# Attention and product-key experts on one core: a new opening, 36 sums per head in place of 64, and six low halves in place of eight split by TensorE

### What does this kernel compute?

```python
x = x + xattn(layernorm(x), ctx_1024, w_q, w_k, w_v)          # causal softmax(q k^T / 16) v
h = layernorm(x)
xn = rmsnorm(h, norm_w)
q = (xn @ w_q.T).reshape(b, t, 8, 2, 128)
sim1, sim2 = q[..., 0, :] . keys[:, :, 0], q[..., 1, :] . keys[:, :, 1]    # 64 each, per head
s1, i1 = top_k(sim1, 8); s2, i2 = top_k(sim2, 8)
all_sc = s1[:, None] + s2[None, :]                            # 8 x 8 sums
fs, pk = top_k(all_sc, 8); fi = (i1 * 64 + i2)[pk]            # 8 experts per head
hidden = gelu(xn . expert_down[fi]) * relu(fs)
x = x + sum(hidden * expert_up[fi])
```

### What was edited?

Seven things. (1) TensorE gets products that nobody reads: of a zeroed tile in the opening, and of `down_t` in iteration 1. (2) The largest values and scales of the two expert matrices and of the keys are found in another order on VectorE, and for batch 1 the moments and normalisation move earlier. (3) The turning of `down` on TensorE is spread from slots 8, 11 and 13 over slots 7 to 13 and slot 4 of iteration 1. (4) `up` isn't copied and split through TensorE's banks in 16 steps but in 8: ScalarE writes the high half from the loaded data, GpSimd scales it in place and subtracts. (5) In iteration 1 the one-hot tiles are built up to a slot earlier, and the picks are turned after the attention's step. (6) Of the 8 x 8 sums of a head only the first row and four of each of the other seven are formed, 36, and the ranks are worked out from the place in that list. (7) Per batch TensorE and ScalarE make six low halves and VectorE ten, where it was eight and eight.

```diff
...
+    NSUM = K + (K - 1) * K // 2
...
-    UP_AT = {0: (0, 2), 1: (2, 4), 5: (4, 6), 6: (6, 8), 7: (8, 10), 8: (10, 12), 9: (12, 14), 10: (14, 16)}
+    UP_STEP = 4
+    NUP = NE // UP_STEP
     TURNED = 6
-    DOWN_AT = {8: (0, 1), 11: (1, 4), 13: (4, 8)}
+    DOWN_AT = {(0, 7): (0, 1), (0, 8): (1, 2), (0, 9): (2, 3), (0, 11): (3, 4), (0, 13): (4, 6), (1, 4): (6, 8)}
     HOT_AT = (6, 8, 9, 10, 11, 12, 13, 14)
+    HOT_FIRST = (6, 8, 9, 10, 11, 12, 12, 13)
     HBUF = 3
     LOW_LAG = 2
+    LOW_LEFT = (0, 2, 3, 4, 6, 13)
...
+            nc.gpsimd.memset(blank, 0.0).then_inc(blank_ready, 1)
...
-            nc.gpsimd.tensor_tensor(ident_up, ident[:], up_scale.to_broadcast([P, P]),
-                                    ALU.mult).then_inc(ident_up_ready, 1)
+            for u in range(NUP):
+                pool.wait_ge(up_hi_ready, u + 1)
+                nc.gpsimd.tensor_tensor(
+                    up_in[:, up_tiles(u), :], up_in[:, up_tiles(u), :],
+                    up_scale.unsqueeze(1).to_broadcast([P, UP_STEP, D]), ALU.mult).then_inc(up_scaled, 1)
+                pool.wait_ge(up_scaled, u + 1)
+                nc.gpsimd.tensor_tensor(up[:, up_tiles(u), 1, :], up_in[:, up_tiles(u), :], up[:, up_tiles(u), 0, :],
+                                        ALU.subtract).then_inc(up_lo_ready, 1)
...
-                    if lagged(stages, k, LOW_LAG) and n % 2 == 0:
+                    if lagged(stages, k, LOW_LAG) and k in LOW_LEFT:
...
-                    if it == 1:
-                        for u in pairs_at(k):
-                            act.wait_ge(up_copied, u + 1)
-                            nc.scalar.activation(up[:, 2 * u : 2 * u + 2, 0, :], pair_bank(u),
-                                                 ACT.Copy).then_inc(up_hi_ready, 1)
-                        for u in pairs_at(k - 1):
-                            act.wait_ge(up_left, u + 1)
-                            nc.scalar.activation(up[:, 2 * u : 2 * u + 2, 1, :], pair_bank(u),
-                                                 ACT.Copy).then_inc(up_lo_ready, 1)
+                    if it == 1 and k < NUP:
+                        if k == 0:
+                            act.wait_ge(up_scale_ready, 1)
+                        nc.scalar.activation(up[:, up_tiles(k), 0, :], up_in[:, up_tiles(k), :], ACT.Copy,
+                                             scale=up_scale).then_inc(up_hi_ready, 1)
...
             def keys():
-                down_largest(3)
                 dve.wait_ge(keys_raw_ready, 2 * ND)
                 nc.vector.tensor_reduce(key_max, flat(keys_raw), X, ALU.max,
                                         apply_absolute_value=True).then_inc(key_max_ready, 1)
-                down_scales()
                 dve.wait_ge(key_max_shared, 1)
                 st.link(ts(key_scale, key_scale, 1e-30, None, ALU.max))
                 power_of_two(key_exp, key_scale, st)
                 inverse(key_scale, key_exp, st)
                 st.link(ts(key_scale, key_scale, FULL, None, ALU.mult))
                 dve.sem_inc(key_scale_ready, 1)
-                up_largest(0)
+                z_low(0, 0)
+                x_normalise(1)
                 dve.wait_ge(keys_hi_ready, 1)
                 nc.vector.scalar_tensor_tensor(keys_q[:, 1], keys_raw, key_scale, keys_q[:, 0], ALU.mult,
                                                ALU.subtract).then_inc(keys_q_ready, 1)
+
+            def z_low(b, it):
+
+                dve.wait_ge(copied, copy_no(b, "z_hi"))
+                after(dve, h_filled, (it - 2) * NPAIR)
...
             def best_sums(b, pick):
                 after(dve, s_filled, b * NG)
-                pairs = [P, NT * NHEAD, K, K]
                 side = lambda s: top[:, s].rearrange("p t h k -> p (t h) k")
+                every = sums.rearrange("p t h a -> p (t h) a")
+                pick.add(nc.vector.tensor_tensor(
+                    every[:, :, 0:K], side(0)[:, :, 0:1].to_broadcast([P, NT * NHEAD, K]), side(1), ALU.add))
+                pairs = [P, NT * NHEAD, K - 1, K // 2]
                 pick.link(nc.vector.tensor_tensor(
-                    sums.rearrange("p t h (a b) -> p (t h) a b", a=K), side(0).unsqueeze(3).to_broadcast(pairs),
-                    side(1).unsqueeze(2).to_broadcast(pairs), ALU.add))
+                    every[:, :, K:].rearrange("p g (a b) -> p g a b", b=K // 2),
+                    side(0)[:, :, 1:].unsqueeze(3).to_broadcast(pairs),
+                    side(1)[:, :, 0 : K // 2].unsqueeze(2).to_broadcast(pairs), ALU.add))
                 settle(dve)
                 for t in range(NT):
                     for h in range(NHEAD):
...
             def find_ranks(pick):
                 at = best_at.rearrange("p t h k -> p (t h k)")
-                pick.add(ts(rank[:, 0], at, 3, None, ALU.logical_shift_right))
-                pick.add(ts(rank[:, 1], at, K - 1, None, ALU.bitwise_and))
+                row, rows = quarter[:, 0], quarter[:, 1]
+                pick.link(ts(row, at, 2, None, ALU.logical_shift_right))
+                pick.add(ts(rank[:, 0], row, -1.0, 0.0, ALU.add, ALU.max))
+                pick.link(nc.vector.scalar_tensor_tensor(rows, row, 2.0, row, ALU.is_ge, ALU.mult))
+                pick.add(nc.vector.scalar_tensor_tensor(rank[:, 1], rows, -4.0, at, ALU.mult, ALU.add))
...
-                    if lagged(stages, k, LOW_LAG) and k % 2:
+                    if lagged(stages, k, LOW_LAG) and k not in LOW_LEFT:
...
-                            if "following" in stages:
+                            if "following" in stages and it > 0:
...
-                    if "pick" in stages and k in HOT_AT:
-                        one_hot(HOT_AT.index(k), it - 1, hot)
+                    if "pick" in stages:
+                        for g in hot_groups(it, k):
+                            one_hot(g, it - 1, hot)
                     if "front" in stages:
-                        if k == 9:
-                            dve.wait_ge(copied, copy_no(b, "z_hi"))
-                            after(dve, h_filled, (it - 2) * NPAIR)
-                            nc.vector.scalar_tensor_tensor(
-                                flat(z16[:, it % 3, 1]), f_ps[1][:], Z_SCALE, flat(z16[:, it % 3, 0]), ALU.mult,
-                                ALU.subtract).then_inc(z_lo_ready, 1)
-                    if "following" in stages and k == 10:
+                        if it > 0 and k == 9:
+                            z_low(b, it)
+                    if "following" in stages and it > 0 and k == 10:
                         x_normalise(it + 1)
                     if "front" in stages:
-                        if it == 0 and k == 9:
-                            up_largest(1)
-                            up_largest(2)
                         if k in (12, 13):
                             search(0, k == 13, b)
                         if k in (14, 15):
...
                         down_largest(1)
                     if it == 0 and k == 3:
                         down_largest(2)
-                    if it == 0 and k == 12:
+                    if it == 0 and k == 5:
+                        x_moments(1, front)
+                        up_largest(0)
+                        down_largest(3)
+                    if it == 0 and k == 6:
+                        down_scales()
+                    if it == 0 and k == 10:
+                        up_largest(1)
+                    if it == 0 and k == 13:
+                        up_largest(2)
                         up_largest(3)
-                    if it == 0 and k == 14:
+                    if it == 0 and k == 15:
                         up_scales()
...
+            def stay_busy(count, into, of=blank):
+
+                for _ in range(count):
+                    mm(into[:], of[:, 0:P], of[:, 0:BANK], start=True, stop=True)
+
+            pe.wait_ge(blank_ready, 1)
+            stay_busy(8, bank[3])
             pe.wait_ge(attn_loaded, 16 * 2)
             pe.wait_ge(consts, 1)
             for w in range(2):
...
                         t = turn(bank[w][:, c * D + a * P : c * D + (a + 1) * P], attn_in[:, w, a, c * P : (c + 1) * P],
                                  ident[:])
             t.then_inc(attn_turned, 1)
+            stay_busy(5, bank[3])
             pe.wait_ge(attn_t_ready, 2)
             for a in range(ND):
                 for c in range(ND):
                     t = mm(bank[2][:, a * D : (a + 1) * D], attn_t[:, 0, c, a * P : (a + 1) * P], attn_t[:, 1, c, :],
                            start=(c == 0), stop=(c == ND - 1))
             t.then_inc(wqk_made, 1)
-            pe.wait_ge(wqk_ready, 1)
             def keys(k):
-
+                if k < 2:
+                    stay_busy(3, bank[0])
                 if k == 3:
                     pe.wait_ge(norm_loaded, 16)
                     for a in range(ND):
...
                         for g in range(NHEAD // 2):
```

(123 more changed lines are left out.)

### What did one profiled run look like?

The page is one execution under the profiler, slowest core; times in us unless marked ns, Lnnn a source line. Parts: engine busy times, 40 slices in busy tenths (PEclk is TensorE's granted clock), DMA queues, the critical chain, the costliest instruction groups (busy, mean ns, idle before and its releaser), DMA issues.

```text
span 1158.3 us, 38461 instructions
## 1 busy us (share of the span) xinstructions
PE 1116.5 (96%) x15946; PEld 915.5 (79%) x15946; DVE 1036.9 (90%) x3977; ACT 736.2 (64%) x1273; POOL 22.2 (2%) x25
## 2 busy tenths in 40 slices
PE   6788899999999999999999999999999999998998
PEld 4665678878788888878788887878888887876887
DVE  3787999999999999999999999999999999998833
ACT  2277666666666676666676676576666666664654
POOL 7000000000000000000000000000000000000000
PEclk9599899999999999999999999999999999998999
DMA  9300000000000010101000000000000000000000
GB/s 332 126 2 20 11 11 3 29 3 29 3 20 12 3 29 3 29 3 29 3 20 12 2 29 3 29 2 23 9 20 12 2 20 3 10 3 10 3 11 10
DMA packets 18462, 26.96 MB, mean 23 GB/s; under 512 B 1008, under 2 KB 17264, under 8 KB 17264
## 3 DMA queue, kind: packets, MB, share of 16 engines
q1 hardware_dynamic: 18288, 24.51, 6.5%
HBM read 20.32 MB, written 4.19 MB: 21 GB/s over the span
## 4 chain that ended last, share of the span: by engine, by line
PE 84%; DVE 10%; ACT 2%; issue 2%; POOL 1%; DMA 1%; SPq 0%; DVEq 0%; ACTq 0%; POOLq 0%
PE bank L1068 27%; PE bank L1049 18%; PE bank L1051 9%; PE bank L1102 9%; PE bank L1193 7%; PE bank L1074 2%; PE bank L1177 2%; PE bank L1148 2%; PE bank L1165 2%; PE bank L1129 2%; DVE top_at L717 2%; PE bank L1155 2%; DVE hot_a L811 1%; PE bank L1021 1%; PE bank L989 1%
## 5 line engine op out<-in xcount | busy, mean ns | idle before, releaser
L1068 PE MATMUL bank<-z,down_t 128*128 128x256 f16 x3072 | 380.9, 274 | 1.4 <-DVE w_lo L840 0.9
L1049 PE MATMUL bank<-up,w_hi 128*128 128x256 f16 x2048 | 350.3, 273 | 6.5 <-DVEq L862 5.4
L1068 PEld LDWEIGHTS bank<-z,down_t 128*128 128x128 f16 x3072 | 296.5, 98 | 53.6 <-ACT w_lo L449 3.9
L458 ACT ACTIVATE bank<-bank,gelu_scale 128x512 f32<-128x512 f32 x256 | 169.5, 662 | 197.6 <-PE bank L1068 189.9
L1051 PE MATMUL bank<-up,w_lo 128*128 128x256 f16 x1024 | 279.7, 273 | 0.0
L1049 PEld LDWEIGHTS bank<-up,w_hi 128*128 128x128 f16 x2048 | 199.2, 98 | 48.8 <-issue 12.1
L495 ACT ACTIVATE s_all<-bank,s_scale 128x512 f32<-128x512 f32 x256 | 161.8, 684 | 84.8 <-PE bank L1102 84.8
L832 DVE TENSOR_TENSOR bank<-bank,s_all 128x512 f32<-128x512 f32 x256 | 177.7, 694 | 13.1 <-ACT bank L458 6.9
L442 ACT ACTIVATE w_hi<-bank 128x512 f16<-128x512 f32 x256 | 153.2, 598 | 50.2 <-DVE bank L832 50.0
L811 DVE TENSOR_TENSOR hot_a<-codes_t,col 128x2048 f16<-128x2048 f16 x128 | 155.5, 1214 | 3.0 <-PE bank L1102 2.5
L1102 PEld LDWEIGHTS bank<-hot_b,hot_a 64*128 64x128 f16 x8192 | 111.0, 93 | 32.8 <-issue 28.1
(11 more groups left out here) (134 smaller groups left out, 1098.8 us busy)
## 6 DMA issues: line engine op xcount, KB each, us to landing
x_in<-in_x SPq DMA_DIRECT2D x16, 256.0 KB, 2.8
q_t<-in_ctx SPq DMA_DIRECT2D x16, 256.0 KB, 3.0
s_all<-in_L_ffn_expert_down SPq DMA_DIRECT2D x4, 1024.0 KB, 10.7
s_all<-in_L_ffn_expert_up SPq DMA_DIRECT2D x4, 1024.0 KB, 13.8
out_dram<-x SPq DMA_DIRECT2D x16, 256.0 KB, 2.2
up<-in_L_ffn_w_q SPq DMA_DIRECT2D x1, 2048.0 KB, 12.6
up<-in_L_ffn_keys SPq DMA_DIRECT2D x2, 256.0 KB, 13.6
up<-in_L_xattn_w_q SPq DMA_DIRECT2D x1, 256.0 KB, 2.7
```

The lines of the kernel that those rows point to most:

```text
L458: nc.scalar.activation(tile, tile, ACT.Gelu, scale=gelu_scale[:, 0:1]).then_inc(gelu_ready, 1)
L1049: mm(acc[t], w_hi[:, (n - UP_LAG) % WBUF, e, cols], up[:, 2 * j + e, part, :], start=(j == 0 and e == 0 and t == 0 and part == 0), stop=Fa ...
L1068: h = mm(h_ps[n % HBUF][:, e * NTOK : (e + 1) * NTOK], down_t[:, gp, a, j * P : (j + 1) * P], z16[:, (it + 1) % 3, zp, a, :], start=(e == ...
```

### How fast was the old version?

| what | before |
|---|---|
| median of 3 runs | 1152.45 us (1152.11 to 1152.71) |
| the profiled execution's own time | 1160.08 us |
| span of the trace | 1158.3 us |
| mean granted TensorE clock | 0.981 |
| busy: TensorE, VectorE, ScalarE, GpSimd | 96%, 90%, 64%, 2% |
| first dense product | at about 149 us |
| iteration 1 | from about 80 us |

### What happened to the run time?

Run time went up by 3.0%.

| what | before | after |
|---|---|---|
| median | 1152.58 us (4 runs) | 1188.32 us (4 runs, 1187.70 to 1189.18) |
| ratio after to before | | 1.0305, 95% interval 1.0289 to 1.0321 |
| span of the trace | 1158.3 us | 1185.6 us |
| first sums' maximum to first dense product | 77.3 to 128.9: 51.6 us | 74.6 to 143.6: 69.0 us |
| steady period (seven batches / 7) | 65.46 us | 66.56 us |

The change made the kernel 35.7 us slower. The traces differ by only 27.3 us because the profiled execution of before took longer than the others: 1160.08 us beside a median of 1152.58 us. In that trace the first dense product (with `down_t`) starts at 128.9 us, and not at about 149 us as the forecast had it.

What follows compares the result with a forecast made beforehand. The prediction took TensorE to bound the steady iterations and a chain over several engines the opening. From 1152.45 us it took 6 us (steady) and 16 us (opening), giving 1130 us, range 1118 to 1143 us.

Steps and rivals of the forecast that it cites:

- GpSimd's 16 passes end ahead of the dense products and cost nothing: Opening: 16 GpSimd passes of 1024 elements take about 36 us, end at about 112 us, and add no time.
- the strongest way against itself: GpSimd and VectorE slow each other in iteration 1, VectorE's low halves stall steady batches 1 us: 1170 us; slower overall 0.06.
- VectorE has about 2.6 us idle per batch, so two more subtractions fit: Steady part: VectorE takes two more subtractions of 0.68 us per batch within about 2.6 us idle of some 67 us.
- The term of 6 us gained: Steady part: two low halves per batch leave TensorE, 32 matmuls of 0.22 us, 7 us, of which 6 us counted.
- The shorter sums give back part: Steady part: shorter sums return part of the 1.4 us per batch that two more subtractions cost VectorE.
- The unread products hold the clock and save 6 us on the keys: Opening, keys times query weights (13.56 us): clock held at 1.0 instead of 0.50 saves 6 us, less about 1 us.
- Steps that leave VectorE's chain save 3 us: Opening: one reduction of 2.29 us and scale steps of about 1 us leave VectorE's chain behind the keys, saving 3 us.
- TensorE's relief in iteration 1 saves 8: Iteration 1: the second matrix's split, about 14.6 us, leaves TensorE; 8 us counted, moved parts of the first matrix included.

### Why was the prediction wrong?

The forecast was 1130 us, 22 us faster; measured were 1188.3 us, 35.7 us slower. Two parts of the change, each put alone into the kernel before, make up nearly the whole loss. With the second matrix's split moved to ScalarE and GpSimd, and nothing else of the change, the kernel took 20.2 us longer than before (1173.9 against 1153.7). With six low halves in place of eight on TensorE alone it took 14.5 us longer (1167.1 against 1152.6). Together that is 34.7 us of the 35.7. The main cause is the first: VectorE's small steps wait for GpSimd's passes, and iteration 1 grew by 20 us with them.

**"GpSimd's 16 passes end ahead of the dense products and cost nothing": this failed, and it is the main cause.** The passes did take what was forecast, some 34 us in all, and they ended at 118 us, well before the first dense product at 143.6 us. But while they run, VectorE's steps wait for them. In the changed kernel a step on 128x4 elements took 2.09 us, where it took 0.17 us before, and it ended with GpSimd's pass of about 2.1 us. Under passes of 4.5 us, in another kernel, such steps took 4.4 us. In a pause of GpSimd of 4.4 us between two passes they took 0.16 and 0.17 us. VectorE has long runs of small dependent steps in iteration 1 (ranks, scales, the inverse root), and thirteen of its steps were stretched, by some 22 us in all. From the first maximum over sums to the first dense product the kernel before took 51.6 us; the changed one took 69.0 us, and 48.9 us when GpSimd's passes were left out and the low half of the second matrix with them. TensorE meanwhile was busy 2.16 us from 100 to 110 us and 3.28 us from 110 to 120 us, and its granted clock in the latter was 0.50; what that cost by itself wasn't measured. The Trainium skill, "SBUF — State Buffer", section "Who interferes with whom", says that a VectorE instruction with two SBUF inputs contends with a GpSimd instruction that reads SBUF, that `tensor_scalar` can do so in its two-port modes, and that whoever issues first has the shared ports for its whole instruction while the other blocks. The trace agrees in which steps were hit: tensor-scalar and two-input steps were, up to 3.10 us, while the maxima with one input kept their 0.18 us between 74.6 and 76.3 us, when GpSimd was at work too. The prediction named this, and a stall of 1 us a batch, as the strongest way against itself, at 1170 us, and gave all slower outcomes together 0.06: it was GpSimd's own length that was priced, not the number of VectorE's steps that would meet it.

**"VectorE has about 2.6 us idle per batch, so two more subtractions fit": this failed.** Busy 192.21 of 200 us was read as room. As a total the work did fit: with ten low halves and the shorter sums VectorE was busy 189.94 of 200 us. But a total over a batch hides the place: the change put the low halves of slots 7 to 12 all on VectorE, which has the one-hot tiles and searches there, and in slots 6 to 15 it now sets the pace. The period rose from 65.46 to 66.56 us, and TensorE, which had been full, was without work for 4.3 us in 200. With eight low halves again on TensorE the period fell to 65.41 us, with six in other slots to 65.75 us. So the slots were most of it; the other 0.34 us go with the count or with slots still not the best. The term of 6 us gained became a loss of 12 to 15 us: 11.8 us came back with eight low halves in the changed kernel, 14.5 us were lost by six in the kernel before.

**"The shorter sums give back part": true, and small.** With 36 sums and eight low halves VectorE was busy 189.60 of 200 us in place of 192.21, and the period changed by 0.05 us, as TensorE bounds it then. With ten low halves on VectorE the period was 66.76 us with 64 sums and 66.56 us with 36: 0.20 us a batch given back of 1.30.

**"The unread products hold the clock and save 6 us on the keys": no run shows this gain.** The products of keys and query weights took 13.56 us at a granted clock of 0.50 in the one profiled execution of before. That execution took 1160.08 us, where the median was 1152.58 us. In both kernels with the old opening whose traces were taken later, without unread products, the same 64 products took 275 ns each and 7 us together, as in the changed kernel. Of the later executions of the kernel before one took 1160.49 us at a mean granted clock of 0.982, the fourteen others 1152 to 1156 us at 0.988 to 0.993. About a quarter of the gain forecast, 5 of 22 us, was taken from an execution that isn't like those behind the median.

**"Steps that leave VectorE's chain save 3 us, and TensorE's relief in iteration 1 saves 8": the first isn't seen, the second mostly not.** The first maximum over sums starts at 74.6 us in the changed kernel, and at 72.8 and 70.7 us in the two later traces with the old opening. TensorE's relief is real, but it was hardly on the path: even with GpSimd's passes left out, iteration 1 is only 2.7 us shorter (48.9 against 51.6).

What each of the remaining parts (unread products, new order of scales and of the turning, earlier one-hot tiles) is worth alone wasn't measured. Together with the 36 sums they leave about 1 us (35.7 less 34.7). Behind that small number gains and losses may cancel: iteration 1 is about 3 us shorter by them (69.0 against the 72.0 us with the split alone), and the first maximum comes 2 to 4 us later.

### What carries over to other kernels?

Before work is given to an idle GpSimd, count VectorE's dependent steps of the kinds hit here (tensor-scalar, two inputs) that run at the same time: each can cost one GpSimd instruction, whatever its own size. Give GpSimd work where VectorE is off the path; whether shorter instructions would have cost less wasn't tried. The idle time of a second engine over a whole batch doesn't say that more work fits: look at the stretch where the work would land. And compare the profiled execution's own time with the median before pricing a low clock from it.

### What did the runs show of the hardware that wasn't expected?

- A stretched VectorE step lasts as long as GpSimd's instruction beside it: 2.1 us beside passes of 128x1024, 4.4 us beside passes of 128x2048, for steps on 2 to 4 elements per partition. GpSimd gives way too, but less: its pass of 1.89 us took up to 2.77 us when a large step of VectorE came first, and up to 2.87 us in the kernel with the split alone.
- With GpSimd's passes left out of the end of its program, its `iota` near the start began 8.4 us later (10.60 in place of 2.25 us), in both such kernels. The profile shows no releaser for the wait. The cause is open.
- The granted clock differed between executions of the same opening: 0.50 from 30 to 40 us in the profiled execution of before, 0.90 in that of before with six low halves, 0.94 in that of before with GpSimd's split. What decides it is open.
